# Window sums by key position, packed constants and new orders in an eight-core audio layer

### What does this kernel compute?

```python
def _L0_tok_ref(x, W_qry, W_key, v, b):
    WIN = 9
    n_w = L - WIN + 1
    idx = jnp.arange(n_w)[:, None] + jnp.arange(WIN)[None, :]
    x_win = x[:, idx]
    x_ctr = x[:, WIN // 2:WIN // 2 + n_w]
    key = jnp.einsum('nwsc,cu->nwsu', x_win, W_key)
    qry = jnp.einsum('nwc,cu->nwu', x_ctr, W_qry)
    score = jnp.einsum('nwsu,u->nws', jnp.tanh(qry[:, :, None, :] + key + b), v)
    weight = jax.nn.softmax(score, axis=2)
    return jnp.einsum('nwsc,nws->nwc', x_win, weight)
...
h = _L0_tok_ref(x, ...)
h = h + _L0_attn_ref(_layernorm(h, axis=-1), ...)
h = h + _L0_ffn_ref(_layernorm(h, axis=-1), ...)
```

### Which lines change?

- The sums of queries and keys are laid out by key position: row r of the tanh tile holds the keys at positions r, r + 9, r + 18, ..., each with its nine queries, so that a window's nine terms stand in one column. A score group reads 63 consecutive columns (36 matmuls a pair; before, 136 with diagonal reads). The tile grows from 252 to 269 columns a row.
- Pair 1 is summed on VectorE in one instruction; pairs 2 and 3 on GpSimd in nine instructions each. The score products of pair 0 wait part by part.
- The 0/1 constants band and spread come as packed bfloat16; the identity comes with the first piece of the constants; the placing of v is made on the chip (tok shrinks to two columns).
- The cast of pick moves from VectorE to ScalarE, and later.
- x is loaded, and the output stored, in 1 KB runs, x in two loads (pair 0 first); there are four stores in place of eight.
- The orders of all engines are new, with warming products at five places in place of four.

The diff, cut (of the orders, the first lines; the rest of them is reordered too):

```diff
-SUMS_ON_DVE = (0,)
+SUMS_ON_DVE = (0, 1)
...
-for _name, _width in (("tmap", 2 * C), ("ident", 128), ("band", 256), ("spread", 512), ("lower", 64), ("rankmax", 8),
-                      ("pick", 16), ("centre", C)):
+for _name, _width in (("tmap", 2 * C), ("ident", 128), ("centre", C), ("spread", 256), ("band", 128), ("lower", 64),
...
+CONST_FIRST = CONSTS["centre"][0]
+LEAD = WIN - 1
+SPAN = TOKENS // WIN + 2
+SKEWED = LEAD + WIN * SPAN
+KQ = LENGTH + 12
...
-    ("warm", 0, 0), ("kq", 0, 0), ("kq", 1, 1), ("maps", 0, 2), ("kq", 2, 4), ("sc", 0, 5), ("warm", 1, 6),
-    ("scn", 0, 6), ("kq", 3, 7), ("warm", 2, 6), ("sc", 1, 6), ("et", 0, 0), ("scn", 1, 1), ("rp", 0, 6),
-    ("products", 0, 4), ("agg", 0, 2), ("et", 1, 3), ("hn", 0, 0), ("rp", 1, 7), ("sc", 2, 6), ("agg", 1, 7),
...
+    ("warm", 0, 0), ("kq", 0, 0), ("kq", 1, 1), ("maps", 0, 2), ("kq", 2, 0), ("sc", 0, 1), ("kq", 3, 4),
+    ("scn", 0, 5), ("warm", 1, 5), ("sc", 1, 5), ("et", 0, 6), ("scn", 1, 7), ("rp", 0, 5), ("products", 0, 0),
+    ("agg", 0, 2), ("et", 1, 3), ("hn", 0, 6), ("rp", 1, 4), ("sc", 2, 5), ("agg", 1, 4), ("scn", 2, 5),
+    ("warm", 2, 2), ("hn", 1, 2), ("nst", 0, 0), ("warm", 3, 6), ("g0", 0, 6), ("warm", 4, 4), ("nst", 1, 4),
+    ("mx0", 0, 0), ("mx1", 0, 2), ("g1", 0, 6), ("mx3", 0, 0), ("mx2", 0, 4), ("sc", 3, 2), ("mx6", 0, 6),
+    ("et", 2, 3), ("mx7", 0, 0), ("mt0", 0, 2), ("g0", 1, 4), ("rp", 2, 6), ("mx4", 0, 2), ("g1", 1, 0),
...
-        tok = sb("tok", [128, 2 + WIN * 32])
+        tok = sb("tok", [128, 2])
+        vplace = sb("vplace", [128, WIN, 32])
         warm = sb("warm", [128, 1])
-        vplace = tok[:, 2:].rearrange("p (r m) -> p r m", m=32)
         pick = sb("pick", [128, 8, 128], BF16)
...
-        kq = sb("kq", [128, 2, 2, 264])
-        tanh = sb("tanh", [128, 2, WIN, PADDED])
+        kq = sb("kq", [128, 2, 2, KQ])
+        tanh = sb("tanh", [128, 2, WIN, SKEWED])
...
         def query_plus_key(engine, p, rows):
 
-            slot = p % 2
             n = rows.stop - rows.start
-            key = kq[:, slot, 0, WIN - 1 - rows.start:WIN - rows.start]
-            query = kq[:, slot, 1, WIN // 2:WIN // 2 + 1]
-            return engine.tensor_tensor(tanh[:, slot, rows, :], steps_of(query, [0, n], [1, PADDED]),
-                                        steps_of(key, [-1, n], [1, PADDED]), ALU.add)
+            lines = kq[:, :, :, :].rearrange("p slot k l -> p (slot k l)")
+            at = 2 * KQ * (p % 2) + rows.start
+            key = lines[:, at:at + 1]
+            query = lines[:, at + KQ + WIN // 2 - LEAD:at + KQ + WIN // 2 - LEAD + 1]
+            to = tanh[:, p % 2, rows.start, rows.start:rows.start + 1]
+            return engine.tensor_tensor(steps_of(to, [SKEWED + 1, n], [WIN, SPAN], [1, WIN]),
+                                        steps_of(query, [1, n], [WIN, SPAN], [1, WIN]),
+                                        steps_of(key, [1, n], [WIN, SPAN], [0, WIN]), ALU.add)
 
         @block.sync
         def _(sp):
             sp.dma_start(xt[:, 0, :], xt_v[:, 0, :]).then_inc(xt_loaded[0], 16)
-            sp.dma_start(const[:, 0:2 * C], io["const"][:, 0:2 * C]).then_inc(tmap_loaded, 16)
+            sp.dma_start(const[:, 0:CONST_FIRST], io["const"][:, 0:CONST_FIRST]).then_inc(tmap_loaded, 16)
             sp.dma_start(maps_in, io["maps"]).then_inc(maps_loaded, 16)
+            sp.dma_start(const[:, CONST_FIRST:], io["const"][:, CONST_FIRST:]).then_inc(const_loaded, 16)
             sp.dma_start(xt[:, 2:PAIRS, :], xt_v[:, 2:PAIRS, :]).then_inc(xt_loaded[2], 16)
-            sp.dma_start(const[:, 2 * C:], io["const"][:, 2 * C:]).then_inc(const_loaded, 16)
+            sp.dma_start(xin[:, 0], io["x"][:, 0]).then_inc(x_loaded[0], 16)
             sp.dma_start(wo_in, io["Wout"].rearrange("(h p) c -> p h c", p=128)).then_inc(wo_loaded, 16)
-            sp.dma_start(xin[:, :, :, :, :].rearrange("p j b lt c -> p (j b lt) c"), x_v).then_inc(x_loaded, 16)
+            sp.dma_start(xin[:, 1:], io["x"][:, 1:]).then_inc(x_loaded[1], 16)
             late = [(biases[:, :], io["biases"]), (w2[:, :, :], io["W2T"])]
             for to, of in late:
                 sp.dma_start(to, of).then_inc(late_loaded, 16)
@@ -334,18 +342,17 @@
                     sp.wait_ge(experts_summed, 2 * (p + 1))
                 else:
                     sp.wait_ge(last_summed, 1)
-                for b in range(2):
-                    sp.dma_start(out_v[p, b], res[:, p, 2 * b:2 * b + 2, :]).then_inc(out_stored, 16)
-
-            maxima(0, 0); maxima(0, 1); maxima(1, 0); denominators(0); maxima(1, 1); maxima(2, 0); denominators(1)
-            maxima(2, 1); maxima(3, 0); denominators(2); maxima(3, 1); denominators(3); store(0); store(1); store(2)
+                sp.dma_start(io["out"][p], res[:, p]).then_inc(out_stored, 16)
+
+            maxima(0, 0); maxima(0, 1); maxima(1, 0); denominators(0); maxima(1, 1); denominators(1); maxima(2, 1)
+            maxima(2, 0); maxima(3, 0); denominators(2); maxima(3, 1); denominators(3); store(0); store(1); store(2)
             store(3)
-            sp.wait_ge(out_stored, 2 * 16 * PAIRS)
+            sp.wait_ge(out_stored, 16 * PAIRS)
 
...
-            for t in (kq[:, :, :, LENGTH:264], sn[:, :, :, :], wt[:, :], mx[:, :, :, :]):
+            for t in (kq[:, :, :, LENGTH:], vplace[:, :, :], sn[:, :, :, :], wt[:, :], mx[:, :, :, :]):
...
-                query_plus_key(nc.gpsimd, p, slice(0, WIN)).then_inc(pool_summed, 1)
-
-            sums(1); sums(2); sums(3); expert_sum(0, 0); expert_sum(0, 1); expert_sum(1, 0); expert_sum(1, 1)
+                for line in range(WIN):
+                    last = query_plus_key(nc.gpsimd, p, slice(line, line + 1))
+                last.then_inc(pool_summed, 1)
+
...
+            def set_up_pick():
+
+                act.wait_ge(const_loaded, 16)
+                of = cst("pick").rearrange("p (k par o) -> p k par o", par=2, o=1)
+                nc.scalar.activation(pick[:, :, :].rearrange("p k (par c) -> p k par c", par=2),
+                                     of.broadcast_to([128, 8, 2, C]), ACT.Copy).then_inc(pick_ready, 1)
...
-            keys_queries(0); keys_queries(1); window_tanh(0, 0); window_tanh(0, 1); window_tanh(0, 2); set_up_maps()
+            keys_queries(0); window_tanh(0, 0); keys_queries(1); window_tanh(0, 1); set_up_maps(); window_tanh(0, 2)
             keys_queries(2); score_rows(0); window_tanh(1); window_exp(0); score_rows(1); window_weights(0)
...
+            keys_queries(0); window_tanh(0, 0); keys_queries(1); window_tanh(0, 1); set_up_maps(); window_tanh(0, 2)
...
+            keys_queries(3); window_exp(1); window_tanh(2); window_out(0); set_up_products(); window_weights(1)
+            set_up_pick(); squares1(0); score_rows(2); window_out(1); squares1(1); norm1_cols(0); window_exp(2)
+            gram_out(0, 0); window_tanh(3); norm1_cols(1); gram_out(0, 1); score_rows(3); maxima(0, 0)
...
-                V.tensor_scalar(vplace, vplace, tok[:, 0:1], None,
-                                ALU.mult).then_inc(v_placed, 1)
-
-            def set_up_pick():
-
-                dve.wait_ge(const_loaded, 16)
-                of = cst("pick").rearrange("p (k par o) -> p k par o", par=2, o=1)
-                V.tensor_copy(pick[:, :, :].rearrange("p k (par c) -> p k par c", par=2),
-                              of.broadcast_to([128, 8, 2, C]))
+                for b in range(2):
+                    at = slice(C * b, C * b + C)
+                    last = V.tensor_copy(steps_of(vplace[at, 0, WIN * b:WIN * b + 1], [33, WIN]),
+                                         tok[at, 0:1].broadcast_to([C, WIN]))
...
+                hold(dve, const_loaded, 16)
                 V.tensor_tensor(band[:, :, :, :].rearrange("p b t w -> p b (t w)"),
                                 bank_of("rp", p).rearrange("p (b w) -> p b w", b=2),
-                                cst("band").rearrange("p (o w) -> p o w", o=1).broadcast_to([128, 2, 256]),
+                                cst("band").bitcast(BF16).rearrange("p (o w) -> p o w", o=1).broadcast_to([128, 2, 256]),
                                 ALU.mult).then_inc(drained["rp"], 1)
 
...
-            first_sums(0); set_up(); first_sums(1); first_sums(2); set_up_pick(); set_up_maps(); softmax_shift(0)
...
+            set_up(); first_sums(0); first_sums(1); first_sums(2); sums(1); set_up_maps(); softmax_shift(0)
             softmax_norm(0); softmax_shift(1); band_weights(0); softmax_norm(1); set_up_products(); band_weights(1)
-            variance1(0); norm1(0); variance1(1); norm1(1); softmax_shift(2); row_max(0, 1); row_max(0, 0)
-            row_max(0, 2); row_max(0, 3); row_max(0, 4); row_max(0, 5); row_max(0, 6); row_max(0, 7); row_max(1, 1)
-            softmax_norm(2); set_up_experts(); row_max(1, 3); band_weights(2); row_max(1, 7); softmax_shift(3)
...
-                hold(pe, x_loaded, 16)
+                hold(pe, x_loaded[min(p, 1)], 16)
...
```

(135 more changed lines are left out.)

64 lines of the change are left out of this document (9 added, 55 removed), and 54 rows, old and new, of the table PE_ORDER.

### What did one profiled run look like?

How to read it: one execution, slowest core, us unless ns; L and a number is a source line. 1 busy time by engine, 2 the same in 40 slices (tenths; PEclk the granted TensorE clock), 3 DMA queues, 4 the chain that set the end, 5 groups by cost and what they waited for, 6 DMA issues and landing times.

```text
span 204.7 us, 4281 instructions; the slowest of 8 cores (202.3 to 204.7 us)
## 1 busy us (share of the span) xinstructions
PE 185.3 (91%) x1801; PEld 94.9 (46%) x1801; DVE 134.5 (66%) x251; ACT 114.6 (56%) x166; POOL 32.1 (16%) x30
## 2 busy tenths in 40 slices
PE   5596788898999999999999999999999998999940
PEld 2393677463454443544343445455354453543510
DVE  4578296489789569946698146737538239891392
ACT  2264345435747686358886237658675085855620
POOL 2099170000000000000000000005005005280130
PEclk9889655999999999999999999999999999999995
DMA  5977000000000000000000000000000100010011
GB/s 132 257 124 275 6 0 5 3 3 5 2 0 6 5 0 0 5 0 3 5 0 0 2 6 0 3 3 0 0 6 2 25 0 3 0 25 0 3 25 25
DMA packets 6634, 4.94 MB, mean 24 GB/s; under 512 B 4952, under 2 KB 5976, under 8 KB 6616
## 3 DMA queue, kind: packets, MB, share of 16 engines
q1 hardware_dynamic: 6184, 4.26, 8.2%
q10 hardware_dynamic: 432, 0.41, 0.7%
HBM read 4.04 MB, written 0.51 MB: 22 GB/s over the span
## 4 chain that ended last, share of the span: by engine, by line
PE 70%; DVE 12%; ACT 7%; DMA 4%; issue 3%; SPq 1%; ACTq 0%; DVEq 0%
PE psum L997 13%; PE psum L922 12%; PE psum L933 11%; PE psum L985 10%; DMA const<-in_const 4%; ACT prob L401 4%; PE psum L1036 4%; PE psum L1021 3%; PE psum L945 3%; PE psum L897 3%; PE psum L961 2%; DVE pick L618 2%; PE psum L1075 2%; ACT g L488 2%; DVE yw L705 2%
## 5 line engine op out<-in xcount | busy, mean ns | idle before, releaser
L730 DVE TENSOR_REDUCE mx<-psum 128x4 f32<-128x992 f32 x32 | 36.5, 1183 | 5.9 <-PE psum L961 5.7
L401 ACT ACTIVATE prob<-psum 124x992 f32<-124x992 f32 x32 | 30.6, 998 | 7.3 <-PE psum L933 7.1
L385 ACT ACTIVATE hid<-psum 128x992 f32<-128x992 f32 x32 | 30.8, 999 | 3.3 <-PE psum L922 3.1
L933 PE MATMUL psum<-g,nst 64*124 64x496 f32 x128 | 30.9, 593 | 0.6 <-ACT g L488 0.3
L361 POOL TENSOR_TENSOR yw<-yw 124x512 f32<-124x512 f32 x6 | 7.7, 1277 | 149.3 <-DVE yw L705 149.2
L922 PE MATMUL psum<-n2st,w1g 64*128 64x496 f32 x128 | 30.8, 593 | 0.0
L985 PE MATMUL psum<-hid,w 128*64 128x496 f32 x128 | 28.8, 584 | 0.0
L997 PE MATMUL psum<-prob,nn 124*64 124x496 f32 x128 | 28.7, 582 | 0.0
L394 ACT ACTIVATE yt<-psum,biases 128x496 f32<-128x496 f32 x16 | 10.3, 672 | 19.3 <-PE psum L985 19.3
L409 ACT ACTIVATE ut<-psum 128x496 f32<-128x496 f32 x16 | 9.2, 583 | 18.7 <-PE psum L997 18.6
L705 DVE TENSOR_TENSOR yw<-psum,comb 124x1024 f32<-124x1024 f32 x8 | 9.8, 1224 | 13.7 <-PE psum L897 13.6
(11 more groups left out here) (120 smaller groups left out, 234.2 us busy)
## 6 DMA issues: line engine op xcount, KB each, us to landing
const<-in_const SPq DMA_DIRECT2D x1, 524.0 KB, 8.7
w1g<-in_experts SPq DMA_DIRECT2D x1, 516.0 KB, 7.2
hid<-in_last SPq DMA_DIRECT2D x1, 516.0 KB, 9.3
xin<-in_x SPq DMA_DIRECT2D x1, 512.0 KB, 10.2
w<-in_W2T SPq DMA_DIRECT2D x1, 512.0 KB, 6.3
out<-xt SPq DMA_DIRECT2D x8, 62.0 KB
prob<-in_maps SPq DMA_DIRECT2D x1, 384.0 KB, 6.3
xt<-in_xT SPq DMA_DIRECT2D x1, 256.0 KB, 7.3
```

Source lines behind the costliest of these rows:

```text
L385: nc.scalar.activation(hid[:, e, :, :], banks_of(f"l1_{e}", p)[:, :, 0:PAIR], ACT.Relu).then_inc(drained[f"l1_{e}"], 1)
L401: nc.scalar.activation(prob[0:HALF, prob_slot(p, i), :].rearrange("p (k n) -> p k n", k=2), banks_of(f"s{i}", p)[0:HALF, :, 0:PAIR], ACT.E ...
L730: V.tensor_reduce(to[:, :, :, b], banks_of(f"mx{i}", p)[:, :, 0:PAIR].rearrange("p r (k s) -> p r k s", k=2), AX.X, ALU.max).then_inc(drai ...
L933: last = mm(banks_of(f"s{i}", p)[0:HALF, par, 0:PAIR], nst[rows, p % 2, b, tt, 0:HALF], g[rows, p % 2, four, :, b * TOKENS:(b + 1) * TOKEN ...
```

### How long did it take before?

| | before |
|---|---|
| time, median of 3 runs | 207.41 us (207.19 to 208.19) |
| the profiled execution: its time / its span | 206.64 us / 204.7 us |
| PE busy | 185.3 us (91% of the span), 1801 matmuls |
| DVE, ACT, POOL busy | 134.5, 114.6, 32.1 us |
| first score products (L1036) / first gram product (L945) | 13.06 us / 38.86 us |
| const<-in_const, tok<-in_tok, xin<-in_x | 524.0, 145.0, 512.0 KB |

### Faster or slower?

Run time went down by 3.8%.

The kernel takes 199.95 us (198.69 to 200.46, 5 runs) against 207.41 us (207.18 to 208.19, 5 runs): the ratio to the kernel before is 0.9621 (95% interval 0.9578 to 0.9665).

What follows compares the result with a forecast made beforehand. TensorE bounds the kernel from about 48 us on, so gain means reaching it sooner: 2.5 + 4 + 1 less 2 is 5.5 us in the ramp, then 1.3 and 0.5; from 207.4 to 200.1 us, range 196.5 to 204.0.

Steps and rivals of the forecast that it cites:

- The stall beside GpSimd: Ramp, VectorE: the sn multiply took 3.54 us beside a GpSimd sum; nine short sums should leave some 0.5 us.
- the pick cast: Ramp, VectorE behind the late constants: 4.26 us, long because a GpSimd sum runs beside it; removed by moving to ScalarE.
- the cast and the stalls together: Ramp, VectorE: pick cast and stalls beside GpSimd sums give 4 us of the 7 they occupy, part being hidden.
- The score products: TensorE, each pair's score group: from 136 to 36 matmuls, 2.52 us falling to an estimated 1.2 us.
- The hole: Ramp, TensorE: a 2.13 us hole inside one score group may go with fewer instructions; counted as 1 us.
- The ramp: Stretch before the first gram product at 38.86 us: the gram comes 5.5 us earlier, after 2 us for added work.
- shorter score groups for pairs 0 and 1: Ramp, TensorE: the score products of these two pairs get shorter, together 2.5 us.
- pair 3's scores: Inside TensorE's full stretch after the ramp: the score products of pair 3 give 1.3 us.
- 0.5 us off the end: End of the kernel: half as many stores give about 0.5 us.
- the waits that it named as a rival: Full stretch, 1.1 us idle: new orders add eight or nine waits of about 1 us, 209 us; slower had 0.05.

### Why the time fell as forecast, and where the sum was off

The forecast was 200.1 us, with a ramp (the stretch up to the first gram product) 5.5 us shorter and 1.8 us less after it. The time was 199.95 us. The total was right, two of its parts were not, and that they cancelled was luck.

**The main cause.** TensorE reaches its full stretch about 7 us earlier: the first gram product starts at 31.68 us in place of 38.86 on the slowest core. Two things did most of it. First, VectorE's write of the normalised window weights (sn) no longer waits for a whole GpSimd sum: between the first and the second write of the spread weights there are now 4.1 us in place of 6.9. With the GpSimd sums alone put back into one instruction each, the sn write took 3.41 us in place of 0.29, these 4.1 us became 6.8, and the kernel took 202.7 us, 2.7 more. Second, the score products hold TensorE for 4.9 us in place of 13.9. The groups of pairs 1 and 2 stand in the two stages around that one, which are 1.8 and 1.9 us shorter. With each score product cut in two, so that there were about as many as before the change (72 a pair for 68), the kernel took 207.1 us, 7.1 more.

The two add up to more than the 7.5 us won. The cut made holes of about 2 us at two places, while the old kernel had 0 to 2.13 us and 0.75 to 1.24 us, so 7.1 us is more than the old groups cost. Of the losses on the median core, 2.7 us stand ahead of the first row maximum and 2.0 us behind it.

**The stall beside GpSimd: right.** The forecast said that nine short sums leave a stall of some 0.5 us where the long one made 3.5. The two following sn writes take 1.18 us beside the short sums and 0.49 us beside none, 0.35 us each, and the multiply is not held up at all. That the pick cast was long for the same reason holds too: 4.26 us beside a sum, 0.69 without. Taking it off VectorE brought little in its own stage, though: the first softmax step starts 0.9 us earlier in the median, with some 4 us between the cores of one execution. The forecast had 4 us for the cast and the stalls together; the one stall that shows as a stage of its own gave 2.7 us.

**The score products: the size right, the count wrong.** The forecast called it 136 matmuls to 36. These are 68 to 36 products; 136 is the profile's count of instructions, which became 72. The group's time came out as estimated, 1.20 us for 2.52. Twice as many instructions alone cost 0.41 us of that 1.32 (1.61 us when cut in two); the rest is in the old groups' own form, with 7 to 63 columns a product and diagonal reads, and wasn't taken apart. The hole (idle time inside a group) that the forecast had at 1 us was a larger term: in the old kernel two holes took 3.0 us on the slowest core and 1.2 to 2.1 us on the others, and none is left. They are waits for TensorE's own instructions: every one of the 111 holes of this kind in the traces ended 1.2 to 1.6 us after a packet of 16384 bytes of instructions had landed.

**The ramp: 7.2 us in place of 5.5.** The forecast's sum had shorter score groups for pairs 0 and 1 in the ramp and for pair 3 behind it, and left out pair 2. That group stands in the ramp too: it took 3.6 to 4.1 us in the old kernel, with a hole in it, and takes 1.20 us now, and the stage around it is 1.9 us shorter. Part of the saving is lost to a wait of 0.85 us for VectorE's first normalisation.

The clock, which the forecast left out as well, is the smaller part. The slowest old core ran at half clock from 22 to 36 us, and its two sets of products of the weights took 3.9 us there and take 2.2 us now. But they run beside the held-up sn write. On the seven cores that made them at full clock, TensorE waited 2.9 us for that write, on the slow one 0.6 us, and the stage took 6.8 to 7.1 us on all eight. Where the half clock shows is pair 2's group: without its hole it took 2.8 to 2.9 us where such a group takes 2.5 us at full clock.

**After the ramp: the step that failed.** The forecast took 1.3 us off the full stretch (pair 3's scores) and 0.5 us off the end. From the first row maximum to the end the median core takes 163.31 us, before 162.86: 0.45 us more in place of 1.8 us less. The two terms themselves came true: TensorE's busy time in this part fell by 1.2 us on four cores, and from its last product to the end it is 6.3 us, before 6.9. What the forecast put at nothing in its sum are the waits that it named as a rival: TensorE waits 1.45 and 1.30 us for VectorE's second normalisation at 143 and 165 us, where the longest such wait was 0.7 us, and its idle time rose from 2.7 to 4.6 us. That is the 1.9 us on which the gain went. On the other four cores a clock granted at 0.81 for 4 to 5 us took another 0.8 us. The same two waits stand in the variants with the new orders.

**What stays open.** What the packed constants, the longer runs of x and out and the new orders bring was not run alone; the first softmax step is 0.9 us earlier in all. With the sums, the number of score products and the pick cast all put back, six cores at the usual clock spanned 209.5 us in the median, 6 us over the kernel before. That is more than an undo, as the products cut in two have longer holes than the old ones, so it leaves room for a share of the orders and loads. The old score products themselves were not put back under the new orders, and an order without the two waits was not run.

### What carries over to other kernels?

Where VectorE and GpSimd work side by side, look for a small VectorE operation that ends when a GpSimd one does; cut the long one into pieces, even if it then takes longer (5.5 us in place of 4.4 here, off the path). A run of many short matmuls costs more than its busy time: count the matmuls up to each idle piece that ends on "issue", see whether the count is the same in other kernels, and try to have a wait or long products at that place. When summing up a ramp, go through its stages one by one and list every group that stands in each; here the group of pair 2 fell out of the sum. And before a slow product is priced, by its clock or otherwise, see what the next step waits for: the products at half clock cost nothing where VectorE was later still. A new order needs the same look at the stretch that was full before it.

### What did the runs show of the hardware?

TensorE stands still at fixed counts of its own instructions, ahead of the 219th, 472nd and 726th recorded matmul, in different kernels: 0.25 to 2.9 us among short products, though not always there (0.16 us at most ahead of the 219th with the products cut in two), and nothing to be seen if TensorE waits there anyway or the products are long. Such a hole ends 1.2 to 1.6 us after a 16384-byte packet of instructions has landed; there is one packet for 256 matmuls and weight loads. Score matmuls of 32 columns went through at 11.2 ns each (144 in 1.61 us), those of 16 columns at 20.5 ns (190 in 3.89 us, core 1 of the run with the products cut in four): smaller ones were not faster but slower. And with the whole sums and the warming products beside them, the same gap of 1.28 us in TensorE's work was followed within 2.4 us by half clock on four cores of one execution (0.50 to 0.56 granted between 22 and 25 us), while three others with the same gap kept 1.00.
